# Cross attention on one core: row sums and row masks on TensorE, key tiles of 121, and a first batch whose key columns are spread mostly by transfers

## The chip, the core and the metric

One core of one Trainium2 chip runs the whole program. The metric is the device time of one execution in microseconds (us). Engines are named as in the profile: PE (TensorE matmul) and PEld (its weight loads), DVE (VectorE), ACT (ScalarE), POOL (GpSimd), SP (SyncE, which here only issues transfers); SPq and ACTq are the issuing queues.

## The reference

Sixteen batches; each has 100 queries and 1444 keys of width 128, and 16 heads of width 8.

```python
x          # (16, 100, 128)
ctx_1024   # (16, 1444, 128)
Q = relu(x @ Wq + bq); K = relu(ctx @ Wk + bk); V = relu(ctx @ Wv + bv)
scores = einsum('hbqd,hbkd->hbqk', Qh, Kh) / sqrt(8)
scores = where(sum(ctx, -1) == 0, NEG, scores)      # per key
attn   = softmax(scores) * (sum(x, -1) != 0)        # per query row
out    = einsum('hbqk,hbkd->hbqd', attn, Vh) + x
```

## The kernel before

**Tiles and units.** The keys of a batch are cut into KT = 12 tiles of 128 (SKP = 1536 columns, the last 92 are padding). A unit is one key tile and one half of the heads: 24 units a batch. For a unit PE makes the scores (line 549: 4 matmuls, keys stationary as 64 rows x 128 columns, 200 query columns moving), ACT takes the exponential (line 477, 128x800) into one of 6 buffers, and PE multiplies by the values (line 564: 4 matmuls of two records each). Units go in cycles of three: scores of the three units that come next, then a piece of side work, then the value products of these three. A batch is 8 cycles. Since scores run three units ahead, the scores of cycle 7 are already those of the next batch.

**Side work.** Cycles 0 to 3 of batch b project the values of batch b+1 (VALUES, line 516, three key tiles a piece), cycles 4 to 7 project the keys of batch b+2 (KEYS, line 508, 361 columns a piece). All side work goes through one PSUM bank (`work_ps`): PE fills it (`work_filled`), DVE reads it (`work_free`), and PE waits for that reading before it fills the bank again. Batch 0 has 12 pieces instead of 8, since it makes the keys of batch 1 too (FIRST_SIDE_WORK, line 577).

**Keys in parts.** DVE reads the projected keys (`read_keys`, line 773), centres them (`center_keys`, k_high and k_cent, line 788) and makes the low part (`low_keys`, line 793). The quads of heads need every key row four times, as high, low, high, low on partitions 0 to 3 of each group of four. In all batches but the first SP does this with four transfers of 722 KB (`spread_keys`, line 304: two of k_high, and two of k_low after `k_low_ready`), and PE waits for `k_replicated` before the first scores of a batch. In batch 0 PE multiplies by selector matrices (`select_keys`, lines 647 and 648: 3 chunks x 4 quads) and ACT copies the result into k_parts (line 467, 12 copies); six of the copies stand between the first exponentials (LATE_SPREADS).

**Queries.** `query_rep` holds the queries of all batches four times over. It is filled once by four transfers of 800 KB (line 351), before the spreading of batch 1's keys on SP. DVE's `spread_queries(b+1)` (line 839) takes one batch of it at the end of the values of batch b.

**Rows.** x is loaded a second time in rows (x_sb, line 345); DVE sums it (line 946, two pieces, in batch 0), compares with zero (line 951), and SP spreads the mask with 16 small transfers (`spread_masks`, line 334). Behind them on SP stand `load_residual(0)` and `load_residual(1)` (line 318, 8 transfers), the loading of the keys of batch 3, and `spread_keys(2)`.

**The end of a batch.** DVE turns the outputs (line 848), divides and masks (lines 854 to 863), adds the residual (line 868); SP stores.

**Orders that matter here.** SP in the first two batches: query_rep, load_keys(2), spread_keys(1), spread_masks, load_residual(0) and (1), load_keys(3), spread_keys(2), then for each batch store, load_keys, load_residual, spread_keys. DVE in a batch b of the loop: values g0, low keys, values g1, low keys, values g2, outputs of b-1, values g3, spread_queries(b+1), `finish_keep`, bound_scores, four read_keys, split_keys.

## Time and profile before

| | us |
|---|---|
| runs of the kernel before: median (lowest, highest) of 3 | 380.84 (379.0, 381.56) |
| the profiled execution | 380.48 |
| span of its trace | 378.7 |
| PE busy | 357.3 (94%) |
| ACT busy | 303.9 (80%) |
| DVE busy | 240.4 (63%) |
| DMA queue q1, share of 16 engines | 51.8% |

The profile has a page (busy times, the span in slices, the chain of work that ended last, groups of instructions by line) and a trace that can be asked for a timeline, for waits and for busy times by stretch. A timeline row gives the start, the duration, engine, line, operation, tiles, how many instructions it merges (x), and in brackets how long the engine was idle before it and what released it. The program's 1.8 us outside the span are taken as unchanged below.

### The profile page before, as it was taken

How to read it: one execution, taken by the hardware profiler on the slowest of the kernel's cores; microseconds unless marked ns; L12 is line 12 of the kernel's file. 1: busy time of each engine (PE TensorE's matmuls, PEld its weight loads, DVE VectorE, ACT ScalarE, POOL GpSimd, SP SyncE). 2: the span in 40 equal slices, each digit the busy share in tenths (PEclk: the TensorE clock that was granted, in tenths of full speed). 3: DMA queues.
4: the chain of work that ended last, by engine and by line, in shares of the span. 5: the costliest groups of instructions: out<-in, count | busy, mean ns of one | idle time of the engine just before them, and what ended most of it. 6: DMA issues, size and time to landing. Idle time of an engine off the chain costs nothing.

```text
span 378.7 us, 16915 instructions
## 1 busy us (share of the span) xinstructions
PE 357.3 (94%) x6712; PEld 252.0 (67%) x6712; DVE 240.4 (63%) x785; ACT 303.9 (80%) x405; POOL 5.7 (2%) x20
## 2 busy tenths in 40 slices
PE   7997898799999999999999999999999999799991
PEld 5655666467676767676776767676776767577660
DVE  5797948267593939576684939485775937475202
ACT  2487477678888888888888888888888888689990
POOL 4010000000000000000000000000000000000000
PEclk9999999999999999999999999999999999999997
DMA  7529904956383745646373846547363837245100
GB/s 222 137 76 326 340 7 88 335 190 209 109 286 86 271 130 185 212 153 191 134 243 85 303 99 221 178 159 227 126 210 103 295 89 263 62 151 175 13 3 8
DMA packets 42852, 63.42 MB, mean 167 GB/s; under 512 B 28426, under 2 KB 32842, under 8 KB 42826
## 3 DMA queue, kind: packets, MB, share of 16 engines
q1 hardware_dynamic: 42106, 62.15, 51.8%
q10 hardware_dynamic: 720, 0.89, 0.7%
q8 instruction: 21, 0.34, 0.4%
q14 instruction: 5, 0.04, 0.0%
HBM read 14.55 MB, written 0.82 MB: 41 GB/s over the span
## 4 chain that ended last, share of the span: by engine, by line
PE 82%; DVE 6%; SPq 3%; DMA 3%; issue 2%; ACT 1%; DVEq 0%; ACTq 0%
PE psum L564 31%; PE psum L549 26%; PE psum L516 12%; PE psum L508 11%; SPq L334 3%; DMA k_parts<-k_low 3%; PE psum L636 1%; DVE v_biased L810 1%; PE psum L647 1%; DVE values L820 1%; DVE selectors L989 1%; ACT probs L477 1%; ACT k_parts L467 1%; DVE q_sum L946 1%; SPq L301 1%
## 5 line engine op out<-in xcount | busy, mean ns | idle before, releaser
L477 ACT ACTIVATE probs<-psum 128x800 f32<-128x800 f32 x384 | 293.5, 840 | 53.3 <-PE psum L549 53.3
L564 PE MATMUL psum<-probs,values 128*32 128x200 f32 x3072 | 153.7, 333 | 0.0
L549 PEld LDWEIGHTS psum<-query_bd,k_parts 64*128 64x128 f32 x1536 | 96.1, 187 | 44.9 <-issue 40.0
L564 PEld LDWEIGHTS psum<-probs,values 128*32 128x32 f32 x3072 | 97.8, 110 | 40.8 <-issue 19.1
L549 PE MATMUL psum<-query_bd,k_parts 64*128 64x200 f32 x1536 | 120.0, 286 | 1.6 <-DMA k_parts<-k_low 1.4
L773 DVE TENSOR_SCALAR_CACHE_REDUCE k_raw<-psum,bk_sb 128x361 f32<-128x361 f32 (+2 forms) x63 | 37.7, 600 | 88.3 <-PE psum L508 88.2
L508 PE MATMUL psum<-keyT,wk_mixed 128*32 128x361 f32 (+2 forms) x504 | 52.4, 491 | 6.2 <-DMA keyT<-in_ctxT 2.2
L516 PE MATMUL psum<-wv_sb,keyT 128*32 128x129 f32 x1536 | 55.1, 277 | 3.3 <-DVE v_biased L810 3.3
L820 DVE TENSOR_SCALAR values<-v_biased,keep 128x128 f32<-128x128 f32 x192 | 43.8, 289 | 6.4
L516 PEld LDWEIGHTS psum<-wv_sb,keyT 128*32 128x32 f32 x1536 | 38.4, 109 | 10.8 <-DVE v_biased L810 4.0
L810 DVE TENSOR_TENSOR v_biased<-psum,bv_sb 128x384 f32<-128x384 f32 x64 | 35.1, 548 | 0.0
L793 DVE TENSOR_TENSOR k_low<-k_cent,k_high 128x722 fp32r<-128x722 f32 (+2 forms) x33 | 29.0, 882 | 0.2
L508 PEld LDWEIGHTS psum<-keyT,wk_mixed 128*32 128x32 f32 x504 | 10.4, 109 | 16.1 <-issue 7.7
L848 DVE STREAM_TRANSPOSE turned<-psum 128x512 f32<-128x512 f32 x16 | 11.5, 717 | 13.2 <-PE psum L564 11.5
L839 DVE TENSOR_TENSOR query_bd<-query_rep,blockmask 128x200 fp32r<-128x200 f32 x60 | 17.9, 360 | 0.0
L788 DVE TENSOR_SCALAR k_cent<-k_raw,k_max 128x1444 f32<-128x1444 f32 x16 | 15.4, 965 | 0.0
L788 DVE TENSOR_SCALAR k_high<-k_raw,k_max 128x1444 fp32r<-128x1444 f32 x16 | 15.0, 935 | 0.1
L808 DVE TENSOR_SCALAR keep<-psum 128x3 f32<-128x3 f32 x64 | 10.0, 157 | 5.0 <-PE psum L516 1.8
L467 ACT ACTIVATE k_parts<-psum 128x512 fp32r<-128x512 f32 (+1 forms) x12 | 6.3, 604 | 2.9 <-PE psum L648 2.9
L868 DVE TENSOR_TENSOR residual<-residual,o_norm 128x128 f32<-128x128 f32 x16 | 4.7, 292 | 4.3 <-issue 3.2
L863 DVE TENSOR_TENSOR o_norm<-turned,inv_den 128x64 f32<-128x64 f32 x32 | 5.8, 223 | 0.6
L647 PE MATMUL psum<-k_high,selectors 128*128 128x512 f32 (+1 forms) x12 | 5.1, 422 | 0.3 <-ACT k_parts L467 0.2
(64 smaller groups left out, 81.7 us busy)
## 6 DMA issues: line engine op xcount, KB each, us to landing
k_parts<-k_high SPq DMA_DIRECT2D x30, 722.0 KB, 5.0
k_parts<-k_low SPq DMA_DIRECT2D x30, 722.0 KB, 5.5
keyT<-in_ctxT SPq DMA_DIRECT2D x15, 722.0 KB, 4.4
query_rep<-k_parts SPq DMA_DIRECT2D x4, 800.0 KB, 8.0
residual<-in_x SPq DMA_DIRECT2D x64, 12.5 KB
out<-residual SPq DMA_DIRECT2D x64, 12.5 KB
x_sb<-in_x SPq DMA_DIRECT2D x1, 800.0 KB
values<-in_xT ACTq DMA_DIRECT2D x1, 600.0 KB, 6.7
```

Source lines behind the costliest of these rows:

```text
L477: nc.scalar.activation(probs[:, u % PROB_SLOTS], scores_ps[:, u % SCORE_SLOTS, :, 0:QCOLS], ACT.Exp, scale=SCALE).then_inc(probs_ready, 1)
L508: mm = nc.tensor.matmul(bank[m:m + VCOLS, 0:to - at], wk_mixed[:, m:m + VCOLS], keyT[:, parity, at:to], start=True, stop=True)
L516: mm = nc.tensor.matmul(bank[m:m + VCOLS, n * VW:(n + 1) * VW], keyT[:, parity, at + m:at + m + VCOLS], wv_sb[:], start=True, stop=True)
L549: mm = nc.tensor.matmul(scores_ps[:, u % SCORE_SLOTS, j, n * TCOLS:(n + 1) * TCOLS], k_parts[rows, parity, t, kt * P:(kt + 1) * P], query_ ...
L564: mm = nc.tensor.matmul(o_spans[c * VCOLS:(c + 1) * VCOLS, half, :, :, 0:SPAN], values[:, parity, kt, half * HALF_PAIRS + c, :], probs[:, ...
L773: v.tensor_scalar(k_raw[:, at:to], bank[:, 0:to - at], bk_sb[:], None, ALU.add, ALU.max, accum_out=k_chunk_max[:, c:c + 1]).then_inc(free, 1)
L788: v.tensor_scalar(target[:, 0:SK], k_raw[:, 0:SK], 0.0, k_max[:, parity:parity + 1], ALU.max, ALU.subtract).then_inc(done, 1)
L793: v.tensor_tensor(k_low[:, at], k_cent[:, at], k_high[:, at].bitcast(F32), ALU.subtract).then_inc(done, 1)
L810: v.tensor_tensor(v_biased[:, g], work[:, :, 0:D], bv_sb[:].unsqueeze(1).to_broadcast([P, VGROUP, D]), ALU.add).then_inc(free, 1)
L820: v.tensor_scalar(values[:, parity, kt, :, 0:PAIR * DH], v_biased[:, g, n].rearrange("p (a w) -> p a w", w=PAIR * DH), 0.0, keep[:, kt:kt ...
L839: ins = v.tensor_tensor(query_bd[:, parity, t, :].rearrange("p (h q) -> p h q", h=TILE_HEADS), src[:, t].bitcast(F32).unsqueeze(1).to_broa ...
L848: v.transpose(turned[:].rearrange("p h j g w -> p (h j g w)"), o_ps).then_inc(o_copied, 1)
```

## The change

- **Key tiles of 121** (KTILE = 1444/12 rounded up): score matmuls load 121 columns, exponentials and value products use 121 partitions, the value projection loads 32, 32, 32 and 25 columns.
- **Batch 0's keys.** Selectors and ACT copies make only the first 484 columns (8 matmuls, 4 copies); columns 484 to 1444 come by four transfers, two after k_high and two after k_low. Unit 8 waits for them.
- **Rows.** x_sb, its sums and the 16 mask transfers go. PE sums the queries (`sum_queries`, 16 matmuls with one moving column, first piece of side work in batch 0), DVE compares; at the end of batch 0 PE spreads the mask (`pick_rows`, 4 matmuls), DVE copies it (`read_rows`).
- **Queries.** Only the queries of batches 0 to 3 go to query_rep early (4 x 200 KB). The others are split by DVE between the read_keys of batch 2 and go by four transfers of 600 KB, which stand on SP behind spread_keys(2). In the loop, DVE waits for all four (`late_replicated`) before each spread_queries.
- **Order.** SP loads the residuals early. DVE mixes the weights before it makes the selectors. In batch 0 DVE reads values g0 between the centred keys. The bound is made once, in batch 14.

```diff
+    KTILE = -(-SK // KT)
+    SKT = KT * KTILE
-    K_SPREAD_BANKS = ((4, 5, 6, 7), (6, 7, 6, 7), (6, 7, 6, 7))
+    K_SPREAD_BANKS = (4, 5, 6, 7)
-    LATE_SPREADS = {0: (1, (2, 3)), 1: (2, (0, 1)), 2: (2, (2, 3))}
+    BY_COPY = BANK // KTILE * KTILE
+    COPY_UNITS = BANK // KTILE * HALVES
@@ sync
-            sp.dma_start(x_sb[:], x.rearrange("b q d -> q b d")).then_inc(x_loaded, 16)
+            sp.wait_ge(pads_zeroed, 4)
+            load_residual(0, 0)
+            sp.wait_ge(k_high_ready, 1)
+            replicate(0, k_high, (0, 2), BY_COPY)
+            sp.wait_ge(k_low_ready, 1)
+            replicate(0, k_low, (1, 3), BY_COPY)
+            load_residual(1, 1)
...
             spread_keys(1, 1)
-            spread_masks()
-            load_residual(0, 0)
-            load_residual(1, 1)
-            sp.wait_ge(work_filled, KPARTS + VGROUPS)
+            sp.wait_ge(work_filled, SUMS + KPARTS + VGROUPS)
             load_keys(3, 1)
             sp.wait_ge(scores_ready, UNITS)
             spread_keys(2, 0)
+            for ready, source, slots in ((late_high_ready, late_high, (0, 1)), (late_split, late_low, (2, 3))):
+                sp.wait_ge(ready, 1)
+                for n in slots:
+                    sp.dma_start(query_rep[n:P:SLOTS, :, QB * SQ:].bitcast(F32),
+                                 source[:].rearrange("p g n -> p (g n)").bitcast(F32)).then_inc(late_replicated, 16)
@@ tensor
+            def sum_queries(index):
+                work(index)
+                for b in range(B):
+                    mm = nc.tensor.matmul(work_ps[0:SQ, b:b + 1], xT_sb[:, b * SQ:(b + 1) * SQ], ones[:, 0:1],
+                                          start=True, stop=True)
+                mm.then_inc(work_filled, 1)
+            def pick_rows(index):
+                work(index)
+                pe.wait_ge(rows_picked, 2)
+                for g in range(SPANS):
+                    mm = nc.tensor.matmul(work_ps[:, g * B:(g + 1) * B], row_pick[:, g, :], q_mask[:],
+                                          start=True, stop=True)
+                mm.then_inc(work_filled, 1)
+                    elif u == COPY_UNITS:
+                        pe.wait_ge(k_replicated, 16 * SLOTS)
-                        mm = nc.tensor.matmul(scores_ps[:, u % SCORE_SLOTS, j, n * TCOLS:(n + 1) * TCOLS],
-                                              k_parts[rows, parity, t, kt * P:(kt + 1) * P],
+                        mm = nc.tensor.matmul(scores_ps[0:KTILE, u % SCORE_SLOTS, j, n * TCOLS:(n + 1) * TCOLS],
+                                              k_parts[rows, parity, t, kt * KTILE:(kt + 1) * KTILE],
-            FIRST_SIDE_WORK = (((0, NEXT),), ((1, NEXT), (2, NEXT)), ((3, NEXT), VALUES[0]), VALUES[1:2], VALUES[2:3],
-                               (VALUES[3], KEYS[0]), KEYS[1:3], KEYS[3:4])
+            FIRST_SIDE_WORK = (((SUM, NEXT), (0, NEXT)), ((1, NEXT), (2, NEXT)), ((3, NEXT), VALUES[0]), VALUES[1:2],
+                               VALUES[2:3], (VALUES[3], KEYS[0]), KEYS[1:3], (KEYS[3], (ROWS, NEXT)))
-            select_keys(1, (0, 1))
-            first_scores(0)
-            select_keys(1, (2, 3))
-            first_scores(1)
-            select_keys(2, (0, 1))
-            first_scores(2)
-            select_keys(2, (2, 3))
+            for u in range(LEAD):
+                first_scores(u)
@@ vector, first_batch
-                split_keys(1, 1, KPARTS)
+                center_keys(k_high, 1, k_high_ready)
+                read_values(1, 0, used)
+                center_keys(k_cent, 1, k_cent_ready)
+                mask_values(1, 1, 0, used)
                 finish_keys(1, 0)
+                read_values(1, 1, used + 1)
                 finish_keys(1, 1)
...
+                read_keys(2, 0, used)
+                high_queries()
+                read_keys(2, 1, used + 1)
+                read_keys(2, 2, used + 2)
+                low_late_queries()
+                read_keys(2, 3, used + 3)
+                read_rows(used)
+                split_keys(2, used)
@@ vector, batch
+                dve.wait_ge(late_replicated, 16 * SLOTS)
                 spread_queries(b + 1, 1 - parity)
                 finish_keep(b + 1, 1 - parity)
-                bound_scores(b + 1, 1 - parity)
```

## Rows read from the trace of the kernel before

**Rows 1.** The page: the chain that ended last, by engine and by line.

```profile
PE 82%; DVE 6%; SPq 3%; DMA 3%; issue 2%; ACT 1%; DVEq 0%; ACTq 0%
```

**Rows 2.** Busy us and (x) by stretch, then clock, DMA share, GB/s.

```profile
100.00:121.00 21.00, 21.00 (x424) 14.98 (x420) 14.14 (x49) 18.30 (x25) 0.00 (x0) 1.00 0.57 181
349.00:368.00 19.00, 19.00 (x318) 12.95 (x309) 2.65 (x12) 19.00 (x27) 0.00 (x0) 1.00 0.07 8
```

**Rows 3.** DVE's turning of outputs by batch, first and last of twelve.

```profile
79.52 0.72 DVE L848 STREAM_TRANSPOSE turned<-psum 128x512 f32<-128x512 f32 x1
...
311.25 0.72 DVE L848 STREAM_TRANSPOSE turned<-psum 128x512 f32<-128x512 f32 x1
```

**Rows 4.** Groups by line and shape: busy, mean ns of one, idle before.

```profile
L549 PEld LDWEIGHTS psum<-query_bd,k_parts 64*128 64x128 f32 x1536 | 96.1, 187 | 44.9 <-issue 40.0 <-ACT probs L477 3.8 <-DVE v_biased L810 0.4
L516 PEld LDWEIGHTS psum<-wv_sb,keyT 128*32 128x32 f32 x1536 | 38.4, 109 | 10.8 <-DVE v_biased L810 4.0 <-issue 0.9
```

**Rows 5.** Timeline of PE: the loads of one cycle's scores, and selector matmuls of 100 columns.

```profile
139.87 0.74 PEld L549 LDWEIGHTS psum<-query_bd,k_parts 64*128 64x128 f32 x12 [0.32 <-issue]
11.49 0.27 PE L647 MATMUL psum<-k_parts,selectors 128*128 128x100 f32 x1
12.04 0.27 PE L648 MATMUL psum<-k_parts,selectors 128*128 128x100 f32 x1
```

**Rows 6.** Line 636's plain f32 weight loads from 12.1 to 14.3 us: ns min/median/max.

```profile
L636 PEld LDWEIGHTS psum<-values,wq_mixed x6: 190/190/192, 12.1 to 13.6; 128*128 128x128 f32 x6
```

**Rows 7.** Timeline, batch 0: first exponential, first cycles, two waits, its end.

```profile
21.02 0.84 ACT L477 ACTIVATE probs<-psum 128x800 f32<-128x800 f32 x1
25.06 0.92 PE L549 MATMUL psum<-query_bd,k_parts 64*128 64x200 f32 x12
28.41 0.92 PE L549 MATMUL psum<-query_bd,k_parts 64*128 64x200 f32 x12
37.84 0.87 PE L516 MATMUL psum<-wv_sb,keyT 128*32 128x129 f32 x24 [1.86 <-DVE v_biased L810]
47.37 0.81 PE L508 MATMUL psum<-keyT,wk_mixed 128*32 128x361 f32 x8 [1.10 <-DVE k_raw L773]
53.34 0.92 PE L549 MATMUL psum<-query_bd,k_parts 64*128 64x200 f32 x12
```

**Rows 8.** Timeline, batch 1: two waits of PE, and its end.

```profile
68.25 0.81 PE L508 MATMUL psum<-keyT,wk_mixed 128*32 128x361 f32 x8 [2.23 <-DMA keyT<-in_ctxT]
76.67 0.92 PE L549 MATMUL psum<-query_bd,k_parts 64*128 64x200 f32 x12 [1.38 <-DMA k_parts<-k_low]
79.28 0.92 PE L549 MATMUL psum<-query_bd,k_parts 64*128 64x200 f32 x12
```

**Rows 9.** Timeline, batch 2: k_low's transfers, then DVE's and PE's steps.

```profile
86.28 2.71 SPq L301 DMA_DIRECT2D k_parts<-k_low  x2
90.44 1.20 DVE L839 TENSOR_TENSOR query_bd<-query_rep,blockmask 128x200 fp32r<-128x200 f32 x4
91.81 0.59 DVE L773 TENSOR_SCALAR_CACHE_REDUCE k_raw<-psum,bk_sb 128x361 f32<-128x361 f32 x1
93.38 0.81 PE L508 MATMUL psum<-keyT,wk_mixed 128*32 128x361 f32 x8
```

**Rows 10.** Stretches of 1 us, columns as in rows 2: what the transfers moved.

```profile
35.00:36.00 1.00, 0.99 (x16) 0.74 (x12) 0.90 (x2) 0.63 (x2) 0.00 (x0) 1.00 1.01 285
40.00:41.00 1.00, 1.00 (x32) 0.90 (x32) 0.89 (x5) 0.83 (x2) 0.00 (x0) 1.00 1.22 433
```

**Rows 11.** A stretch after the last matmul (ends 370.54), and line 508's early loads.

```profile
374.00:375.00 1.00, 0.00 (x0) 0.00 (x0) 0.00 (x0) 0.00 (x0) 0.00 (x0) 0.92 0.18 22
8.64 0.20 PEld L508 LDWEIGHTS psum<-keyT,wk_mixed 128*32 128x32 f32 x4 [0.66 <-issue]
9.50 0.18 PEld L508 LDWEIGHTS psum<-keyT,wk_mixed 128*32 128x32 f32 x4 [0.66 <-issue]
9.99 0.12 PEld L508 LDWEIGHTS psum<-keyT,wk_mixed 128*32 128x32 f32 x4 [0.31 <-issue]
```

More of the change, by code:

```diff
@@ L460, in _ @@
                 relu_queries(g)
[L462 to L469 removed]
+            for t in range(QUADS):
+                act.wait_ge(first_k_selected, t + 1)
+                nc.scalar.activation(k_parts[:, 0, t, 0:BY_COPY], psum[:, K_SPREAD_BANKS[t], 0:BY_COPY],
+                                     ACT.Copy).then_inc(first_k_spread, 1)
             def batch(b, parity):
@@ L512, in project_values @@
             def project_values(bank, parity, g, n):
-                at = (g * VGROUP + n) * P
-                for m in range(0, P, VCOLS):
-                    mm = nc.tensor.matmul(bank[m:m + VCOLS, n * VW:(n + 1) * VW],
-                                          keyT[:, parity, at + m:at + m + VCOLS], wv_sb[:], start=True, stop=True)
+                at = (g * VGROUP + n) * KTILE
+                for m in range(0, KTILE, VCOLS):
+                    end = min(m + VCOLS, KTILE)
+                    mm = nc.tensor.matmul(bank[m:end, n * VW:(n + 1) * VW],
+                                          keyT[:, parity, at + m:at + end], wv_sb[:], start=True, stop=True)
                 return mm
@@ L594, in side_work @@
                     k, ahead = step
-                    if keys or ahead == NEXT:
+                    if k == SUM:
+                        sum_queries(used)
+                        used = used + 1
+                    elif k == ROWS:
+                        pick_rows(used)
+                        used = used + 1
+                    elif keys or ahead == NEXT:
                         prepare(b + ahead, (parity + ahead) % 2, k, used)
@@ L600, in batch @@
                     units = range(cycle * CYCLE, (cycle + 1) * CYCLE)
-                    for step in side[cycle][:-1]:
+                    early = 0 if first and cycle == 0 else max(len(side[cycle]) - 1, 0)
+                    for step in side[cycle][:early]:
                         side_work(step)
@@ L604, in batch @@
                         next_scores(u + LEAD)
-                    if first and cycle == 0:
-                        pe.wait_ge(first_k_spread, KCHUNKS * QUADS)
-                    for step in side[cycle][-1:]:
+                    for step in side[cycle][early:]:
                         side_work(step)
@@ L937, in batch @@
                         read_keys(b + 2, c, used + c)
-                    split_keys(b + 2, parity, used + KPARTS)
+                    split_keys(b + 2, used + KPARTS)
                 else:
+                    bound_scores()
+                    sum_heads()
                     turn_outputs(b)
-            def sum_queries(part):
-                rows = slice(part * B // 2, (part + 1) * B // 2)
-                dve.wait_ge(x_loaded, 16)
-                v.tensor_reduce(q_sum[:, rows], x_sb[:, rows], AX.X, ALU.add).then_inc(q_summed, 1)
```

267 lines of the change are left out of this document (120 added, 147 removed).

## The prediction

> **What bounds the kernel now.** I read the page first: the chain that ended last is PE for 82% of the span [rows 1]. Then the stretches: between 100 and 121 us PE is busy all 21.00 us, while ACT has 18.30 and DVE 14.14 [rows 2]. So in the middle of the program only what PE itself does counts. In the last batch, which has no side work, it is the other way round: ACT is busy for all 19.00 us [rows 2]. The period is exact: from the turning of outputs at 79.52 to the one at 311.25 there are eleven periods, 21.07 us each [rows 3]. Last I read the timeline of the two batches before that. Batch 0 runs its cycles 1 to 7 from 28.41 to 53.34, and PE waits in them for DVE, 1.86 us at one place and 1.10 at another [rows 7]. Batch 1 takes 53.34 to 79.28 = 25.94 us, 4.9 more than the period; 2.23 us of that is keys of batch 3 that came late and 1.38 us is k_low of batch 2 that came late, both because SP had been busy with small transfers [rows 8].
>
> The change therefore has three places to act: every cycle (tiles of 121), the start with batch 0, and the transfers' order in batch 1. The sum is made against the profiled execution, 380.48 us, which is 0.36 below the median of 380.84 and inside the runs' spread.
>
> **Tiles of 121, every cycle.** A score load of 128 columns takes 187 ns, a load of 32 columns 109 ns: (187 - 109)/96 = 0.81 ns a column [rows 4]. Do loads set the pace of the scores? The 12 loads of a cycle come in six pairs (the two halves of the rows) and last 0.74 us in all, so a pair starts every (0.74 - 0.19)/5 = 0.11 us. The selector matmuls, also with 128-column loads but only 100 moving columns, step from 11.49 to 12.04 in five steps, again 0.11 each [rows 5]. Half the moving columns and the same pace: the load sets it, not the 200 columns. Seven columns less are 7 x 0.81 = 5.7 ns a pair, 34 ns a cycle. Cycles that PE bounds: 8 in each of batches 0 to 13 and 4 in batch 14 (its other four have no side work, and like batch 15 go at ACT's pace) = 116; 116 x 0.034 = 3.9 us less. The exponential and the value products keep their moving columns, and 121 partitions for 128 change nothing in a count of columns; the value projection's last load is smaller, but four column tiles share the time with the other three full. So 0 for these. Bounds: 0 if the pace doesn't follow, 3.9 if it does; I take 3.9, since two rows of different moving size show the same pace.
>
> There is a rule that speaks against 121. The Trainium skill, page "TensorE: Matmul & The Clock Gate", section "Weight-path perf modes", says that fast weight load is used when the number of weights is 128 and the type is not FP32; the score operands are fp32r, so by it 121 columns could turn a fast load into a plain one and the 3.9 us would become a loss. The trace doesn't bear that out: the plain f32 loads of 128 columns take 190 ns [rows 6], the fp32r loads 187 [rows 4], so there is no fast load to lose.
>
> **Start and batch 0.** The work that goes from DVE's and ACT's side: 2 of 3 chunks of selector matmuls, 8 of 12 copies, so scores of units 0 to 2 follow each other without copies between them. I put the first exponential at about 19.9 (21.02 before) and the end of the scores of units 3 to 5 at 22.8 (they started at 25.06) [rows 7]. Added behind them is sum_queries: 16 f32 matmuls of two records, so 32 loads of 100 columns. At the pace of the loads, 0.11 us for 128 columns less 28 x 0.81 ns, that is 0.088 us each, 2.8 us, until 25.6; nothing hides it, as the key projection needs the same PSUM bank after DVE's compare. Then key 0, three value products, key 1, and the scores of cycle 1 at about 28.4, where they were before (28.41). So the start gains nothing. Bounds: 1.4 us if loads and one-column matmuls flow twice as fast, 5.6 if each record waits for the last; the result moves by -1.4 to +2.8.
>
> The transfers of columns 484 to 1444 are four of 491 KB, 2.0 MB. With k_low of batch 0 at about 16 and 285 to 433 GB/s [rows 10] they are down by 22 to 23, unit 8 wants them at 29: hidden. If they were not, batch 0 would grow by what they are late.
>
> From 28.41 on: values g0 no longer stand behind both centrings and both low parts on DVE, which takes away the 1.86 us wait; max_queries, two sums and the bounds leave DVE, which takes away most of the 1.10. DVE's new work, 1.4 us each for high_queries and low_late_queries, lies between the read_keys of cycles 5 to 7 and costs PE waits of some 1.5 us together. PE gets pick_rows, 8 loads of 128 columns at 0.11 and a turn-round, 1.1 us. Stepping through the seven cycles with the old durations I end batch 0 at about 52.1 instead of 53.3: 1.2 us less.
>
> **Batch 1.** The late keys and the late k_low go, since the 16 mask transfers and 8 residual transfers no longer stand before them on SP. That gives back the 4.9 us. But a new wait comes in. SP issues the late queries only after spread_keys(2), whose second half needs both low parts of batch 2's keys. Seen one batch later, where nothing disturbs, that is 86.28 - 79.28 = 7.0 us into the batch [rows 9]. Behind it come k_low's 1.48 MB and the late queries' 2.46 MB, together 3.94 MB. Queues full of such transfers moved 285 to 433 GB/s [rows 10]; at the middle, 359, the 3.94 MB take 11.0 us. Starting 0.8 after the issue they land at 7.8 + 11.0 = 18.8 into the batch. DVE, in program order, waits for them before spread_queries(2), where it arrives at 90.44 - 79.28 = 11.2, although batch 2's queries are in the early part. Behind that wait on DVE stand spread_queries, finish_keep and the reading of key 0; PE waits for this reading before it fills the bank with key 1, at 93.38 - 79.28 = 14.1 [rows 9]. From spread_queries to PE's key 1 DVE needs 91.81 - 90.44 = 1.37, the reading's 0.59 and some 0.15 for its end, 2.1 us. So PE goes on at 18.8 + 2.1 = 20.9 and stands for 6.8 us. At 433 GB/s it is 4.9, at 285 it is 9.6. Nothing lies beside it: PE's next instructions are behind the same bank. What is late next is nothing more, as SP then catches up during the stall.
>
> **The clock.** A stall of 6.8 us is longer than any in this trace between batches. After the last matmul, which ends at 370.54, the granted clock is 1.00 until 374 and 0.92 in the stretch from 374 to 375: it fell to half, 2.4 to 1.2 GHz, near 374.8, 4.3 us after PE stopped [rows 11]. The way back shows only at the start: line 508's groups for 512 columns follow each other by 0.86 us up to 9.50 and by 0.49 or less after it, that is half and full pace, though PE had been busy from 6.16, and before that from 1.13 to 5.34 [rows 11]. Between 3.3 and 8.4 us at half pace cost half of that, 1.7 to 4.2 us. I take 2.2, nearer the short end, since one batch's work is dense behind the stall; 0 if the clock doesn't fall.
>
> **The sum.** 380.48 - 3.9 (tiles) - 1.2 (batch 0) - 4.9 (old waits of batch 1) + 6.8 (late queries) + 2.2 (clock) = 379.5 us. All terms lie on PE's path, so they add.
>
> **Rivals.**
> *The late queries are hidden.* Then there is no stall and no fall: 379.5 - 6.8 - 2.2 = 370.5. It would need the 3.94 MB within some 4 us, nearly 1000 GB/s, or k_low earlier than 7.0 into the batch. The only thing for it is that batch 1's early course may differ from batch 2's.
> *The clock stays up or comes back at once.* 377.3. For it: only one fall is in the trace, and the stall is just 2.5 us longer than the 4.3. Against: nothing keeps PE busy in it.
> *The narrower loads don't shorten the pace* (a fixed step, or another kind of load). Then the 3.9 us are not gained: 383.4, on the other side of 380.48. This decides from a pace that falls by less than a quarter of 34 ns a cycle, 0.9 us in all. For it: pairs at 0.11 us leave open whether the step is columns or a fixed time. Against: durations of 32 and 128 columns differ by 0.81 ns each.
>
> **How the numbers follow.** Chances: the forecast as told 0.50; clock stays 0.20; hidden 0.10; loads without gain 0.13; the rest 0.07, mostly a sum_queries at its upper price or an instruction that comes late at a changed place. The range: the terms' bounds around the likeliest (stall 4.9 to 9.6, clock 0 to 4.2, sum_queries -1.4 to +2.8) don't fall together, so I cut them at about two thirds, 375.0 to 383.8; it takes in the clock rival and nearly all of the loads rival and leaves out the hidden one and the ends. A measurement of this kernel tells about 1% (3.8 us) from no change. Faster by over 1% (below 376.7): all of hidden, a third of the clock rival, a tenth of the forecast = 0.23. Slower by over 1% (above 384.3): a third of the loads rival and small parts of the others = 0.09. Within: 0.68.
>
> **What would show it.** The periods of batches 2 to 13: 21.07 - 0.27 = 20.80 us, and a score load of about 181 ns; 21.07 would speak for the third rival. Thirty-two loads of xT at 0.09 us each around 23 to 26 us. Cycle 1's scores at about 28.4 and batch 1 from about 52. In batch 1 DVE waiting for query_rep some 7.6 us before line 839, PE waiting for line 773 some 6.8, and a granted clock of 0.5 behind it. If DVE has no such wait, the forecast is wrong and the time is near 370.

## The result and the profile after

| | us |
|---|---|
| after: median (lowest, highest) of 9 | 383.48 (382.33, 385.76) |
| before, beside it: median of 9 | 379.51 (378.39, 381.56) |
| ratio, 95% interval | 1.0104 [1.0073, 1.0135] |
| profiled execution of after; span; mean clock | 382.34; 380.6; 0.972 |
| profiled execution of before; span; mean clock | 380.48; 378.7; 0.995 |

The change makes the kernel 1% slower, 4.0 us by the medians. 379.5 was predicted: inside the range, but with the wrong sign. The two profiled executions differ by only 1.9 us: before's lies 1.0 above its median, after's 1.1 below, so 2.1 of the 4.0 us are not in the pair of profiles. The experiments point to the prelude (all that lies ahead of the first scores) for them, but don't settle it.

The page of after: busy us (share) x instructions, then the granted clock in 40 slices, then the chain by line.

```profile
PE 355.5 (93%) x6736; PEld 249.0 (65%) x6736; DVE 234.6 (62%) x768; ACT 300.3 (79%) x397; POOL 6.1 (2%) x21
...
PEclk9988999689999999999999999999999999999997
...
PE psum L583 31%; PE psum L568 25%; PE psum L506 12%; PE psum L515 11%; DMA query_rep<-late_low 2%; DMA bq_sb<-in_bq 2%; SPq L363 1%; DVE values L839 1%; DVE v_biased L829 1%; ACT probs L478 1%; PE psum L535 1%; DVE k_low L810 1%; DVE k_raw L786 1%; DVE query_bd L858 1%; PE psum L660 1%
```

Two transfers are new on the chain, the late queries and the query bias, and the clock is below full in two places, the third and fourth slice (19 to 38 us) and the eighth and ninth (67 to 86 us).

DVE's turning of outputs in after (its first two and its twelfth), which answers to [rows 3]:

```profile
84.72 0.72 DVE L867 STREAM_TRANSPOSE turned<-psum 128x512 f32<-128x512 f32 x1
105.51 0.72 DVE L867 STREAM_TRANSPOSE turned<-psum 128x512 f32<-128x512 f32 x1
...
313.41 0.72 DVE L867 STREAM_TRANSPOSE turned<-psum 128x512 f32<-128x512 f32 x1
```

The first is 5.2 us later than before's at 79.52; eleven periods on it is 2.2 later (a period is 20.79 us instead of 21.07); the span ends 1.9 later. Batch 1 begins at 53.05 instead of 53.34 [rows 7]. So by place: -0.3 up to batch 1, +5.5 from there to the first turning (5.4 in batch 1 itself), -3.0 in eleven periods, -0.3 at the end, together +1.9.

**Batch 1.** After's timeline, SP, DVE and PE, to be held against [rows 8, 9]:

```profile
60.03 1.18 SPq L303 DMA_DIRECT2D k_parts<-k_low  x2
61.25 2.90 SPq L363 DMA_DIRECT2D query_rep<-late_high  x2
64.19 3.36 SPq L363 DMA_DIRECT2D query_rep<-late_low  x2
73.84 1.20 DVE L858 TENSOR_TENSOR query_bd<-query_rep,blockmask 128x200 fp32r<-128x200 f32 x4 [9.37 <-DMA query_rep<-late_low]
66.50 0.88 PE L568 MATMUL psum<-query_bd,k_parts 64*121 64x200 f32 x12
75.80 1.43 PE L506 MATMUL psum<-keyT,wk_mixed 128*32 128x361 f32 x8 [8.41 <-DVE k_raw L786]
77.00 2.23 PE L583 MATMUL psum<-probs,values 121*32 121x200 f32 x24
79.16 0.96 PE L568 MATMUL psum<-query_bd,k_parts 64*121 64x200 f32 x12
84.39 0.88 PE L568 MATMUL psum<-query_bd,k_parts 64*121 64x200 f32 x12
```

The wait is where it was predicted: the late transfers stand behind k_low, DVE waits 9.37 us before line 858, PE 8.41 us for DVE's reading. The key projection behind it takes 1.43 us instead of 0.81 and the value products 2.23 instead of 1.20. Their stretches of 1 us (columns as in [rows 2]):

```profile
68.00:69.00 1.00, 0.00 (x0) 0.00 (x0) 0.00 (x0) 1.00 (x2) 0.00 (x0) 1.00 1.14 427
69.00:70.00 1.00, 0.00 (x0) 0.00 (x0) 0.00 (x0) 0.30 (x1) 0.00 (x0) 0.56 1.02 331
71.00:72.00 1.00, 0.00 (x0) 0.00 (x0) 0.00 (x0) 0.00 (x0) 0.00 (x0) 0.50 1.00 322
72.00:73.00 1.00, 0.00 (x0) 0.00 (x0) 0.00 (x0) 0.00 (x0) 0.00 (x0) 0.50 0.47 75
79.00:80.00 1.00, 1.00 (x16) 0.79 (x12) 0.00 (x0) 0.26 (x1) 0.00 (x0) 0.82 0.16 15
```

The clock fell from 2.4 to 1.2 GHz near 69.1, while PE stood, and came back near 79.4, 3.6 us after PE went on. The queues' rate dropped near 72.3, but DVE's wait ended only at 73.7, as the chain has it:

```profile
65.90 7.80 DMA query_rep<-late_low
```

**Batch 0.** PE's timeline from the first scores, against [rows 7], and three stretches:

```profile
18.88 0.46 PE L568 MATMUL psum<-query_bd,k_parts 64*121 64x200 f32 x4
19.70 1.12 PE L568 MATMUL psum<-query_bd,k_parts 64*121 64x200 f32 x12 [0.36 <-DVE v_biased L829]
21.09 0.46 PE L568 MATMUL psum<-query_bd,k_parts 64*121 64x200 f32 x4 [0.27 <-ACT probs L478]
21.82 0.46 PE L568 MATMUL psum<-query_bd,k_parts 64*121 64x200 f32 x4 [0.27 <-ACT probs L478]
22.21 3.28 PE L535 MATMUL psum<-ones,values 128*100 128x1 f32 x32
25.85 1.43 PE L506 MATMUL psum<-keyT,wk_mixed 128*32 128x361 f32 x8 [0.36 <-DVE q_mask L968]
30.41 0.93 PE L568 MATMUL psum<-query_bd,k_parts 64*121 64x200 f32 x6
```

```profile
24.00:25.00 1.00, 1.00 (x12) 1.00 (x12) 0.00 (x0) 0.00 (x0) 0.00 (x0) 0.87 0.91 318
30.00:31.00 1.00, 1.00 (x10) 0.59 (x8) 0.46 (x1) 0.00 (x0) 0.00 (x0) 0.50 0.00 0
31.00:32.00 1.00, 1.00 (x14) 0.82 (x16) 0.14 (x2) 0.82 (x2) 0.00 (x0) 0.72 0.00 0
```

Here the clock fell too, at 24.7, though PE has a record for nearly all of the time, and came back at 31.6. That was in no term of the sum. The sums of the queries stand in the middle of it; they or the pauses ahead of them could be the cause.

### The profile page after: what moved, and what is told of

It is laid out like the page before. It is cut to its first block, busy times and chain, and to the rows that moved or that the text cites. A ratio compares the mean times of both kernels' runs of the same rounds, so it can differ in the third digit from the quotient of the medians.

```text
span 380.6 us, 16925 instructions
## 1 busy us (share of the span) xinstructions
PE 355.5 (93%) x6736; PEld 249.0 (65%) x6736; DVE 234.6 (62%) x768; ACT 300.3 (79%) x397; POOL 6.1 (2%) x21
## 4 chain that ended last, share of the span: by engine, by line
PE 82%; DVE 7%; DMA 4%; issue 3%; SPq 1%; ACT 1%; ACTq 0%; DVEq 0%
PE psum L583 31%; PE psum L568 25%; PE psum L506 12%; PE psum L515 11%; DMA query_rep<-late_low 2%; DMA bq_sb<-in_bq 2%; SPq L363 1%; DVE values L839 1%; DVE v_biased L829 1%; ACT probs L478 1%; PE psum L535 1%; DVE k_low L810 1%; DVE k_raw L786 1%; DVE query_bd L858 1%; PE psum L660 1%
## 5 line engine op out<-in xcount | busy, mean ns | idle before, releaser
L478 ACT ACTIVATE probs<-psum 121x800 f32<-121x800 f32 x384 | 293.0, 841 | 60.6 <-PE psum L568 60.6
L583 PE MATMUL psum<-probs,values 121*32 121x200 f32 x3072 | 155.7, 336 | 0.0
L583 PEld LDWEIGHTS psum<-probs,values 121*32 121x32 f32 x3072 | 96.8, 111 | 43.8 <-issue 19.8
L568 PEld LDWEIGHTS psum<-query_bd,k_parts 64*121 64x121 f32 x1536 | 92.5, 182 | 45.7 <-issue 39.3
L568 PE MATMUL psum<-query_bd,k_parts 64*121 64x200 f32 x1536 | 116.9, 282 | 1.2 <-ACT probs L478 0.8
L515 PE MATMUL psum<-wv_sb,keyT 128*32 128x129 f32 (+1 forms) x1536 | 54.7, 277 | 0.0
L839 DVE TENSOR_SCALAR values<-v_biased,keep 121x128 f32<-121x128 f32 x192 | 43.1, 283 | 6.3
L515 PEld LDWEIGHTS psum<-wv_sb,keyT 128*32 128x32 f32 (+1 forms) x1536 | 38.0, 108 | 7.2 <-issue 0.6
L829 DVE TENSOR_TENSOR v_biased<-psum,bv_sb 121x384 f32<-121x384 f32 x64 | 35.1, 548 | 0.0
L827 DVE TENSOR_SCALAR keep<-psum 121x3 f32<-121x3 f32 x64 | 10.0, 156 | 1.7 <-PE psum L515 1.4
(70 smaller groups left out, 73.7 us busy)
```

What stands on the lines that cost most here:

```text
L478: nc.scalar.activation(probs[0:KTILE, u % PROB_SLOTS], scores_ps[0:KTILE, u % SCORE_SLOTS, :, 0:QCOLS], ACT.Exp, scale=SCALE).then_inc(pro ...
L515: mm = nc.tensor.matmul(bank[m:end, n * VW:(n + 1) * VW], keyT[:, parity, at + m:at + end], wv_sb[:], start=True, stop=True)
L568: mm = nc.tensor.matmul(scores_ps[0:KTILE, u % SCORE_SLOTS, j, n * TCOLS:(n + 1) * TCOLS], k_parts[rows, parity, t, kt * KTILE:(kt + 1) * ...
L583: mm = nc.tensor.matmul(o_spans[c * VCOLS:(c + 1) * VCOLS, half, :, :, 0:SPAN], values[0:KTILE, parity, kt, half * HALF_PAIRS + c, :], pro ...
L829: v.tensor_tensor(v_biased[0:KTILE, g], work[:, :, 0:D], bv_sb[0:KTILE].unsqueeze(1).to_broadcast([KTILE, VGROUP, D]), ALU.add).then_inc(f ...
L839: v.tensor_scalar(values[0:KTILE, parity, kt, :, 0:PAIR * DH], v_biased[0:KTILE, g, n].rearrange("p (a w) -> p a w", w=PAIR * DH), 0.0, ke ...
```

## The experiments

The kernels e1 to e4, e5 to e8 and e9 to e12 each have the runs of the kernel before that were made beside them; its row gives their medians, after's first. "L" stands for the first edit, which most of the others include. "First scores" is the start of the first L568 row of the profile, "batch 1" the start of that batch's scores.

| kernel | median (range), us | ratio to before [95%] | first scores | batch 1 | span |
|---|---|---|---|---|---|
| before | 379.5, 380.4, 380.8, 380.8 | 1 | 20.39 | 53.34 | 378.7 |
| after | 383.48 (382.33-385.76) | 1.0104 [1.0073, 1.0135] | 18.88 | 53.05 | 380.6 |
| e1 late transfers first = L | 374.59 (374.21-375.48) | 0.9856 [0.9809, 0.9902] | 21.30 | 55.49 | 372.5 |
| e2 tiles of 128 | 390.76 (389.76-391.55) | 1.0280 [1.0231, 1.0329] | 19.87 | 54.25 | 387.9 |
| e3 sums with 32 columns | 384.95 (383.37-385.73) | 1.0114 [1.0061, 1.0168] | 20.17 | 55.95 | 383.0 |
| e4 one sum | 380.29 (379.11-382.31) | 1.0008 [0.9978, 1.0038] | 20.60 | 50.54 | 380.6 |
| e5 before + tiles of 121 | 375.68 (375.0-376.37) | 0.9870 [0.9844, 0.9896] | 18.75 | 51.61 | 373.3 |
| e6 L, one sum, fillers | 370.90 (370.39-371.63) | 0.9745 [0.9719, 0.9771] | 21.17 | 51.64 | 368.6 |
| e7 L, three fillers | 374.20 (372.1-376.76) | 0.9847 [0.9800, 0.9895] | 20.20 | 53.31 | 370.2 |
| e8 L, query bias second | 375.15 (374.78-376.93) | 0.9846 [0.9821, 0.9872] | 21.14 | 56.92 | 375.2 |
| e9 L, one filler | 373.90 (372.85-375.34) | 0.9815 [0.9776, 0.9854] | 20.45 | 55.02 | 373.5 |
| e10 L, residual later | 373.37 (372.42-377.41) | 0.9846 [0.9779, 0.9913] | 19.66 | 52.22 | 370.7 |
| e11 L, ACT's old queue order | 371.08 (370.56-371.25) | 0.9748 [0.9713, 0.9783] | 18.17 | 52.34 | 369.3 |
| e12 L, one filler, e10, e11 | 370.97 (369.27-371.46) | 0.9736 [0.9693, 0.9779] | 17.52 | 52.15 | 369.3 |

### The late transfers: e1

```diff
-            sp.wait_ge(scores_ready, UNITS)
-            spread_keys(2, 0)
             for ready, source, slots in ((late_high_ready, ...), (late_split, ...)):
                 ...
+            sp.wait_ge(scores_ready, UNITS)
+            spread_keys(2, 0)
```

> The changed kernel with one move: SP issues the four transfers of the late queries before it waits for batch 0's last scores and spreads the keys of batch 2, instead of behind them. Theory (the wait for the late queries is what costs in batch 1, 8.4 us of standing and then half a clock for 3 to 4 us): DVE's wait before line 858 in batch 1 goes, batch 1 takes 20.8 us and not 31.3, and the time falls by 10.5 us from 383.5 to about 373. Rival A (the transfers of 4 MB only move, and the spreading of batch 2's keys is now late behind them): the first scores of batch 2 wait for k_low, and the time falls by less than 6 us. Rival B (it is the wait instruction's place in the loop, not its lateness): nothing changes.

Measured: 374.59 us. SP ahead of and in batch 1, then DVE in it:

```profile
49.08 1.18 SPq L361 DMA_DIRECT2D query_rep<-late_high  x2
52.80 1.37 SPq L361 DMA_DIRECT2D query_rep<-late_low  x2
57.35 2.39 SPq L303 DMA_DIRECT2D k_parts<-k_high  x2
66.64 1.19 DVE L858 TENSOR_TENSOR query_bd<-query_rep,blockmask 128x200 fp32r<-128x200 f32 x4
```

The same transfers, issued 11 to 12 us earlier, and DVE's row has no wait left. Batch 1 lasts 76.28 - 55.49 = 20.79 us, one plain period, instead of 84.39 - 53.05 = 31.34. By the ratios the order alone is worth (1.0104 - 0.9856) x 380 = 9.4 us; by the two profiles 10.5 us in batch 1. Part is given away in the prelude, where this profile's first scores come 2.4 us later, of which more below.

### The tiles: e2 and e5

e2 is the changed kernel with `KTILE = P`; e5 is the kernel before with `KTILE = -(-SK // KT)` in the scores, exponentials, value projections and value products, and nothing else.

> The changed kernel with key tiles of 128 as before (the part of the first batch that is copied is then 512 columns). Theory (a weight load's columns set the pace of the scores): the period of batches 2 to 13 goes back from 20.79 to 21.07 us and the time rises by 3.5 to 4 us, to about 387.4. Rival (the shorter period comes from something else in the change, such as the bound that left the loop): the period stays at 20.79 and the time at 383.5.

> The kernel before with key tiles of 121 rows instead of 128 in scores, exponentials, value projections and value products, and nothing else of the change. Theory (the price of the tiles stands alone): every load and matmul row of 121 instead of 128 weights saves what the change showed from batch to batch, 21.07 - 20.79 = 0.28 us for a batch, over 14.5 batches 4.0 us: 379.5 - 4.0 = 375.5 us, clock 1.00 in all of batch 0. Rival (ScalarE or VectorE paces the batches when TensorE gets faster, so the saving was bought only together with the other parts): under 1 us, 378.5 to 379.5. Rival (the old waits of batch 1, 2.23 and 1.38 us, grow by what TensorE gains there): 375.8, with these two waits longer by 0.3 us together.

Measured: 390.76 and 375.68 us. The score loads of e2 and of after, by line and shape (columns as in [rows 4]):

```profile
L568 PEld LDWEIGHTS psum<-query_bd,k_parts 64*128 64x128 f32 x1536 | 97.6, 189 | 45.3 <-issue 38.8 <-ACT probs L478 4.7 <-DVE v_biased L829 0.5
```

```profile
L568 PEld LDWEIGHTS psum<-query_bd,k_parts 64*121 64x121 f32 x1536 | 92.5, 182 | 45.7 <-issue 39.3 <-ACT probs L478 5.4 <-DVE v_biased L829 0.5
```

With 128 columns a load takes 189 ns and batch 2 lasts 107.83 - 86.76 = 21.07 us; with 121 it is 182 ns and 20.79. In e5 the turning of outputs goes from 77.82 to 306.48 in eleven periods, 20.79 each. So the period follows the load, in both kernels, by 0.28 us. e5 keeps before's wait for the keys of batch 3 (2.32 us, now with the next projection at half clock, 1.43 us, in place of the wait for k_low) and still gains 5.1 us. Of its profile's 5.4 us, 3.6 are 13 periods, nothing is won in batches 0 and 1 beyond 0.1, and 1.6 lie ahead of the first scores. These 1.6 us can't be put down to the tiles. POOL fills 64 pad columns there instead of 736 (0.30 us instead of 0.71), DVE makes the selectors in 2.02 instead of 2.60 us and mixes wq at 5.26 instead of 5.85; but the clock was also up earlier in this execution, so that PE's first 26 matmuls took 0.94 + 2.63 us instead of 1.70 + 3.51, 1.6 us less (see the prelude). So the tiles' own part is the 3.6 us of the periods; the rest of the medians' 5.1 is not explained.

The tiles are the part of the change that pays: e5 alone is faster than before by 1.3%. e2 loses 7.3 us against after by profile: 3.6 by 13 periods, 1.2 ahead of batch 1 (its first scores are 1.0 later), 1.2 in batch 1, the rest near the end, where its clock dips in one slice. So 387.4, the sum of periods alone, was too low.

### What lowers the clock in batch 0: e3, e4, e6, e7, e9

e3 gives each query sum 32 moving columns instead of one; e4 makes one of the sixteen sums (the mask of all batches is taken from it).

```diff
-                    mm = nc.tensor.matmul(work_ps[0:SQ, b:b + 1], ..., ones[:, 0:1], ...)
+                    mm = nc.tensor.matmul(work_ps[0:SQ, b * 32:(b + 1) * 32], ..., ones[:, 0:32], ...)   # e3
-                for b in range(B):
+                for b in range(1):                                                                    # e4
```

> The changed kernel with 32 moving columns of ones instead of one in each of the 16 matmuls that sum the queries; the number of weight loads is the same, and DVE takes every 32nd column. Theory (PE's clock falls at 24.9 us because one-column matmuls leave the array nearly idle although their records fill the time): with 32 columns the granted clock stays at 1.00 between 25 and 31 us, the sums take the same 3.2 us, and batch 1 begins 2 to 3 us sooner, the time is 2 to 3 us less than 383.5. Rival (the clock falls because of the pauses between 20 and 22 us, before the sums): it falls all the same and the time stays.

> The changed kernel with one of the 16 sums of queries made; the sums of the other 15 batches are left out, and the mask of the first stands for all. It prices the sums: 15/16 of 3.3 us of PE, and the clock that falls behind them. Theory (both are on the path): the key projection of cycle 0 starts near 22.7 and not at 25.85, the clock stays up, and the time falls by 3 to 6 us in all less what DVE's values hold back (they are ready at 22.2), say 4 us. Rival (the first value products wait for something else, and the sums filled a pause): less than 1 us.

Measured: 384.95 and 380.29 us. In e3 the sums start at 23.61 us; in e4 the only sum is two loads. Two stretches of e3, then the clock by slices in e4's page:

```profile
23.00:24.00 1.00, 0.88 (x7) 0.71 (x7) 0.86 (x5) 1.00 (x3) 0.00 (x0) 0.66 0.66 213
24.00:25.00 1.00, 1.00 (x8) 1.00 (x8) 0.00 (x0) 1.00 (x2) 0.00 (x0) 0.50 0.56 208
```

```profile
PEclk9989999689999999999999999999999999899997
```

In e3 the clock was down before a single sum had run, and the sums then took 5.54 us; in e4 it fell at 24.2 with the sums all but gone, though it came back at 27.7 already. (e4's batch 1 starts 2.5 us before after's; 0.9 of that is lost again in batch 1 and 1.6 near the end, where the clock dips near 328 us, behind a wait of PE of 2.4 us for DVE. After and e1 have that wait too, and no dip; what makes the difference was not followed up.) So one-column matmuls don't bring the clock down. They, and 32-column ones as well, only fail to bring it back. What is left as the cause is what stands ahead: the scores of units 1 to 5 with a wait of PE before units 1, 4 and 5. To try it, matmuls whose result nobody reads were put into these waits:

```diff
+            def fillers():
+                for _ in range(3):                       # 1 in e9 and e12
+                    nc.tensor.matmul(work_ps[:, 0:P], ones[:], ones[:], start=True, stop=True)
...          # called ahead of the scores of units 1, 4 and 5, and behind unit 5
```

> The changed kernel with the late query transfers ahead of the key spreads of batch 2, with one of the sixteen query sums (the mask of all batches is taken from batch 0's sum, so 15 sums are left out), and with 3 throw-away matmuls of 128 weights and 128 columns in each of four places where TensorE waits in batch 0: ahead of the scores of units 1, 4 and 5, and behind unit 5. Theory (the pauses and light units between the first scores and the sums drop the clock, the sums do not): granted clock 1.00 from the first scores to the end of batch 0, first key projection 0.81 us instead of 1.43; against the 374.6 us with the late transfers ahead alone, -3.2 for the sums and -1.2 for the clock, +0.3 for the throw-away matmuls: 370.5. Rival (the clock falls at a fixed time behind the first scores or with whatever follows the value projections, not by pauses): the clock is 0.50 from about 25 us for 4 us or more all the same, 372. Rival (fillers delay the scores for which ScalarE waits): 372 with the clock up and the first exponentials later by 0.5 us or more.

> As the run with one sum, but with all sixteen sums: the changed kernel with the late query transfers ahead and the throw-away matmuls in the four pauses, nothing left out. Theory (pauses): clock 1.00 throughout batch 0, the sums take 32 loads at 0.088 = 2.8 us instead of 4.24 (half of which ran at half clock), key projection 0.81: 374.6 - 1.4 - 1.2 + 0.3 = 372.3. Rival (one-column matmuls count as no work for the clock once they last over 2 us): the clock falls during the sums or 1 us behind them, sums about 3 us, 0.50 until 31 or later, 373.5 to 374.6.

> The changed kernel with the late query transfers ahead of the key spreads of batch 2 and all sixteen sums, and one throw-away matmul instead of three in each of the four places. With three they took 0.94 us in a place, 3.8 us together, against 0.9 us of pauses. Theory (it is the pauses that drop the clock, and a little work in them is enough): clock 1.00 through batch 0, from the first scores to the first key projection behind the sums 0.3 us of throw-away work more than the 6.97 us of the changed kernel less 0.4 us of sums at full clock, 7.0 instead of 8.6 us with three; 374.2 - 1.6 = 372.6. Rival (one is too little, the clock falls as without): 0.50 from 25 or 26 us for 6 us, 374.4.

Measured: 370.90, 374.20 and 373.90 us. e7's timeline and clock:

```profile
24.78 0.94 PE L670 MATMUL psum<-ones 128*128 128x128 f32 x6
25.55 2.90 PE L535 MATMUL psum<-ones,values 128*100 128x1 f32 x32
28.81 0.81 PE L506 MATMUL psum<-keyT,wk_mixed 128*32 128x361 f32 x8 [0.36 <-DVE q_mask L980]
```

```profile
PEclk9999999999999999999999999999999999999997
```

With three fillers in each place the clock stays at 2.4 GHz from the first scores through batch 0, in e6's profile and in e7's, sums or no sums: the sums take 2.90 us instead of the 3.01 to 4.93 of the kernels in which it falls, the key projection 0.81 instead of 1.43. With one filler it falls all the same, here in e9:

```profile
24.00:25.00 1.00, 1.00 (x14) 1.00 (x12) 0.14 (x1) 1.00 (x3) 0.00 (x0) 1.00 0.55 205
25.00:26.00 1.00, 1.00 (x10) 1.00 (x9) 0.00 (x0) 0.53 (x1) 0.00 (x0) 0.62 0.63 208
```

So what runs ahead of the sums is the cause, and added work there removes it. But the pauses alone are not: in e9 one filler closes every wait of PE that the trace shows there (PE has a record for all of each microsecond from 21 to 28), and the clock falls. What three fillers give that one doesn't, and which of the four places needs them, is not shown.

From first scores to batch 1 e7 needs 33.11 us, e1 34.19. But the fillers themselves cost: from first scores to the sums 5.35 us instead of 3.33. So by these two profiles half clock costs 1.1 + 2.0 = 3.1 us in batch 0, and 2.0 of it are paid back for avoiding it. For the fillers 0.3 us had been expected, not 2.0. e7's median is only 0.4 below e1's, within the error. Its profile is the fastest of its four runs, with a mean clock of 0.993; the others have 0.980 to 0.988, so in them the clock was down somewhere for longer, and where is not on record. e9's gain isn't told from nothing either.

e6 against e7 is the price of fifteen sums at full clock: 51.64 - 21.17 = 30.47 against 33.11, 2.6 us.

The Trainium skill, page "TensorE: Matmul & The Clock Gate", section "A second HAM failure mode: psum-queue depth-cycling", tells of a kernel in which PE idles briefly between groups of matmuls often enough for the clock to go down and up. After agrees with it: PE stands for 0.27 to 0.36 us between small groups, and the clock goes down and up. e9 goes beyond it: there the clock falls with no such wait in the trace.

### The prelude: e8, e10, e11, e12

In eight profiles with the changed order of loads (after, e1 to e4, e6, e7, e9) the first scores start between 18.88 and 21.30 us, median 20.33; after's own is the earliest of them. A good part of this spread is the clock, not the order of loads. Two rows of after, two of before (PE's first 26 matmuls on data), then PE's other query projections in after, e1 and e11:

```profile
6.41 0.94 PE L660 MATMUL psum<-values,wq_mixed 128*128 128x400 f32 x2 [1.53 <-DVE wq_mixed L1002]
7.28 2.63 PE L506 MATMUL psum<-keyT,wk_mixed 128*32 128x512 f32 x24
6.16 1.70 PE L636 MATMUL psum<-values,wq_mixed 128*128 128x400 f32 x2 [0.82 <-DVE wq_mixed L980]
7.79 3.51 PE L508 MATMUL psum<-keyT,wk_mixed 128*32 128x512 f32 x24
...
11.71 2.28 PE L660 MATMUL psum<-values,wq_mixed 128*128 128x400 f32 x6
12.47 3.94 PE L660 MATMUL psum<-values,wq_mixed 128*128 128x400 f32 x6 [0.69 <-DMA values<-in_xT]
10.99 2.28 PE L660 MATMUL psum<-values,wq_mixed 128*128 128x400 f32 x6 [0.64 <-DMA values<-in_xT]
```

The same 26 matmuls take 3.6 us in after and 5.2 in before: the clock was already up in the one and not in the other. It goes by execution and not by the order: e5, with the old order, has after's pace, e7, with the new one, before's (1.70 + 3.65). So the two profiled executions aren't alike, and up to 1.6 us of after's early start is luck. And in four of the profiles (e1, e2, e6, e8) the clock falls once more ahead of the first scores; in e1 it is 0.50 from 13 to 15 us. Of e1's 2.4 us behind after, 0.8 are the later second query rows (12.47 against 11.71) and 1.7 are this fall (3.94 against 2.28).

ACT's first relu in after, its wait for the query bias:

```profile
2.12 0.45 ACTq L439 DMA_DIRECT2D wq_sb<-in_Wq  x1
2.61 0.56 ACTq L440 DMA_DIRECT2D bq_sb<-in_bq  x1
...
9.22 0.59 ACT L449 ACTIVATE queryT<-psum,bq_sb 128x400 f32<-128x400 f32 x1 [3.88 <-DMA bq_sb<-in_bq]
```

The change had put the key bias first on ACT's queue (before: query weights, first rows, query bias, key bias, second rows), and the residual's small pieces on SP's queue at 4.67. Three edits on top of L:

```diff
+            act.dma_start(bq_sb[:], ...)     # e8: second on ACT's queue, ahead of the rows and wq
...
-            load_residual(0, 0)              # e10: ahead of replicate(0, k_high, ...)
+            load_residual(0, 0)              # e10: behind replicate(0, k_low, ...)
...
+            act.dma_start(wq_sb[:], Wq)      # e11: wq, first xT, bq, bk, second xT, as before the change
```

> The changed kernel with the late query transfers ahead, and on ScalarE's queue the load of the query bias second instead of fourth, ahead of the first query rows and the query weights. Theory (the bias lands late, at 9.2 us, because it is issued at 2.61 instead of 1.75 us as before the change, and the path of the prelude to the first scores runs over it): the first relu starts at about 8.0 instead of 9.2, the first scores at 20.1 instead of 21.3: 374.6 - 1.2 = 373.4. Rival (first query rows and weights, now issued 0.6 us later, or the second load of query rows, which landed at 12.4, set the prelude): first scores at 21 us or later, 374.6. Rival (the first relu waits for the landing of the bias whatever its place, as the small pieces are served behind the large loads): relu at 9 us or later, 374.6.

> The changed kernel with the late query transfers ahead, and on SyncE's queue the residual load of batch 0 behind the key spread of batch 0 instead of ahead of it. Theory (its many small pieces, issued from 4.67 to 12.6 us, delay the landing of the query bias and of the second load of query rows, as its pieces share the DMA engines with them): first relu at about 8.3 instead of 9.2 us, second query projections at full clock behind 10.7, first scores at about 19.3 instead of 21.3: 374.6 - 1.8 = 372.8. Rival (it is the order on ScalarE's queue): first relu at 9 us or later, 374.6. Rival (the residual, now issued from 15.7 us on, holds up the query transfers and the keys of batch 2 behind it and with them batch 1): stalls over 1 us in batch 1, 376 or more.

> The changed kernel with the late query transfers ahead, and ScalarE's queue in the order of the kernel before: query weights, first query rows, query bias, key bias, second query rows. Theory (the query weights and rows came late, the weights ready at 6.05 us instead of 5.3 to 5.6, and the bias at 9.2, since the key bias went ahead): first query projection at about 5.6 instead of 6.4, first relu at 7.9 or before instead of 9.2, first scores at 20.0 instead of 21.3: 373.3. Rival (the key bias now lands late and VectorE's first reading of keys waits for it): the first reading at 9.5 us instead of 8.5, 374.6. Rival (the residual load's small pieces set the landing of the bias, whatever the order): relu at 9 us, 374.6.

> The changed kernel with the four edits together: late query transfers ahead of the key spreads of batch 2, one throw-away matmul in each of four places, residual load of batch 0 behind the key spread, ScalarE's queue in the order of the kernel before. If they add up by the forecasts: 374.6 - 2.0 - 1.8 - 1.3 = 369.5, less if the two edits of the prelude take the same delay away, 371. Rival (what the prelude gains is given back, because ScalarE's relus or the key spread of batch 0 set the first scores): 372.6, as with the throw-away matmuls alone.

Measured: 375.15, 373.37, 371.08 and 370.97 us. The first relu of e8 and of e11:

```profile
9.79 0.59 ACT L449 ACTIVATE queryT<-psum,bq_sb 128x400 f32<-128x400 f32 x1 [4.55 <-PE psum L660]
```

```profile
6.87 0.59 ACT L449 ACTIVATE queryT<-psum,bq_sb 128x400 f32<-128x400 f32 x1 [1.69 <-PE psum L660]
```

e8: the bias is no longer late, but now the query weights are (PE's first projection at 8.02 instead of 6.38): nothing won. e10: the first relu comes at 9.70, the bias is as late as ever without the residual's pieces; its theory falls, and its gain of 1.2 us with runs up to 377.4 isn't told from e1. e11: weights, rows and bias are all there by 6.9 us, the first scores come at 18.17 instead of 21.30, batch 1 3.15 us earlier, the median 3.5 lower (4.1 by the ratios). The runs of e1 and e11 don't overlap, so the order on ACT's queue is a loss of some 3.5 us of its own on top of L. How it comes about is open in part: of the 3.1 us between the two profiles 1.5 are there when the second query projections start, and 1.7 are the fall of the clock in e1, which after, e7, e9 and e10 don't have with the same order. In profiles in which the clock was up early and stayed up to the first scores, these come at 18.88, 20.45 and 19.66 us with the changed order (after, e9, e10) and at 18.17 and 17.52 with the old one (e11, e12). The mean clock is 0.985 or 0.986 in e11's four runs and 0.977 to 0.981 in e1's. And the key bias can stand fourth: DVE's first reading of keys starts at 7.94 us with it, 8.49 without.

e12 adds the other two edits to e11 and gains nothing more: one filler doesn't hold the clock, and e10's edit has nothing to give. e11 and e12 beat both kernels: 2.5 and 2.6% below before.

## Why the prediction was wrong, step by step

By the two profiles 1.0 us less was forecast and 1.9 more came. Of these 2.9 us, 1.7 lie in batch 1 (failed step: the landing of the late queries) and 1.2 ahead of it (failed step: cycle 1 "where they were before", at a full clock). Either was enough to turn the sign, for the forecast lay only 1.0 us on the faster side. The 2.1 us that the pair of profiles lacks come on top (the prelude, below).

- **Tiles (-3.9): right.** Pace 34 ns a cycle, period 20.80, load 181 ns were predicted; 20.79 and 182 were found. The rival of loads without gain, and with it a fast load for 128 weights, is out by e2 and e5.
- **Old waits of batch 1 (-4.9): right.** e1's batch 1 lasts exactly one period.
- **The stall (+6.8): right mechanism, too small.** 8.4 us. k_low was issued 7.0 us into the batch as read, and the rate was met (some 350 GB/s against 359). The failed step is "land at 7.8 + 11.0 = 18.8 into the batch": it took the end of the moving for the landing, and the start was 0.3 us late. The wait ended at 73.7, 20.7 into the batch, 1.4 us after the rate had dropped, and not at 18.8. The Trainium skill, page "DMA: Bandwidth & Descriptors", section "Anatomy of one DMA — SWDGE (gpsimd) path", lays most of a transfer's fixed 2 us on the receipt of its last write; the queue here is SP's, and the 1.4 us agree in kind. That they are such a receipt isn't shown: up to 73.5 the queues still moved 33 to 67 GB/s, and whose pieces these were wasn't separated.
- **The clock behind the stall (+2.2): about right.** 3.6 us at half pace from 75.8 to 79.4, 1.8 us lost. It fell 1.7 us after PE's last matmul there (ends 67.4), not 4.3 as at the end of before [rows 11], which changed nothing, since PE stood for 8. The one fall in the trace before was no measure of how long PE may stand: in e5 the clock is down behind waits of 1.19 and 2.32 us.
- **Batch 0 (-1.2): wrong by two errors of opposite sign.** Failed step: "cycle 1 at about 28.4, where they were before". It was 30.41, because the clock fell at 24.7; the prediction looked for a fall only behind a long stall. The sums began 0.6 us earlier than predicted (22.2 against 22.8), helped by the clock that was up early in this execution, but from there to cycle 1 it took 8.2 us instead of 5.6. At full clock the sums are 2.90 us against the 2.8 predicted. The cycles behind it gained more than predicted: 53.05 - 30.41 = 22.64 us against before's 24.93, 2.3 instead of 1.2. The sum of both is -0.3.
- **The prelude (0): wrong.** The prediction put the start at what the work on PE, DVE and ACT made of it, and gave the new order of loads on ACT's queue no term at all. In after's profile it doesn't show (18.88); on top of L it is 3.5 us by e11's median. It can account for the 2.1 of the 4.0 us that the two profiles lack, but that isn't shown: after itself was not run with the old order, and the clock is a rival. Before's profile has the slow start, after's the fast one, and four of after's nine runs have a mean clock of 0.967 or 0.968 instead of its profile's 0.972: 0.005 of 382 us, up to 1.9 us of PE's time.
- **The profiled execution as base.** 379.5 was summed on 380.48, while the runs beside after had a median of 379.51. With the measured sizes the sum on the profile's span is 378.7 - 0.3 + 5.5 - 3.3 = 380.6, as it must be.
- **Two numbers of its working.** The rival of loads without gain turns the sign when less than three quarters of the 34 ns come (2.9 of 3.9 us), not a quarter; and the parts of "faster by over 1%" add up to 0.22, not 0.23. Neither moved the forecast.

The 0.10 rival, hidden queries, fell: 3.94 MB aren't hidden in 4 us. With the transfers moved, and so the stall gone, e1 takes 374.6 us and not its 370.5: batch 0's clock and the prelude are missing in that sum too. e11, with the old order on ACT's queue besides, comes to 371.1: the change holds 9 us of gain that its orders gave away.

## What to carry to other kernels

When transfers are appended to a queue, ask which consumer waits for all of them; here batch 2's own queries were there, yet DVE waited for everybody's, and putting these four transfers ahead of the four of `spread_keys(2)` was worth 9 us. Count DMA issues that merely change places, at the start above all: query weights and rows ahead of the key bias were worth 3.5 us here. Read the clock not only behind long stalls: in batch 0 it fell among small groups of matmuls with waits of at most 0.36 us, and in e9 with none. And before you read the difference of two profiles, compare PE's pace at their start: 1.6 us of it can be the clock of that execution.

## What was not expected of the hardware

- The clock fell though PE stood for no longer than 0.36 us at a time, and in e9 without any wait that the trace shows. The sixteen sums neither lowered nor restored it: in e7 they began and ended at full clock; in e3 they began at half clock, and 5.54 us of them left it there.
- Half clock in batch 0 costs 3.1 us, more than the 1.8 us behind an 8.4 us stall. In after it lasts from 24.7 to 31.6 us, with the sums running into it; in e4, with one sum, from 24.2 to 27.6.
- SP's issues got slow while the queues were full: `late_low` x2 took 3.36 us in after and 1.37 us in e1.
- The query bias, issued at 1.75 us in e11 and at 2.61 in after, was there before 6.9 us in the one and at 9.2 in the other: 0.9 us later in issue, over 2.3 later in landing, and e10 shows that it wasn't the residual's pieces. What it waited behind stays open.
